# Split waits around attention's sums, and a pointwise product in fp16 halves

## What was changed

The wait for the division is split: pieces 0 to 2 wait for one division fewer than before, piece 3 for the same as before. The first sum of an image goes to a tile of its own, `first_sum`, and is copied into `simg` one step later, where the wait for the store now stands. In the depthwise stage ScalarE evicts both halves of a chunk as fp16, VectorE forms their low parts from PSUM and the high parts, and ScalarE stores both; `dw_d` holds two fp16 values for each fp32 one. The pointwise weights are split likewise, and its product is three fp16 products.

```diff
-    dw_d = nc.dram_tensor("dw_d", [C, NPAIR, NB, 128], F32, kind="Internal").ap()
+    dw_d = nc.dram_tensor("dw_d", [C, NPAIR, NB, 2, 128], F16, kind="Internal").ap()
...
             def chunk_out(i, t):          # ScalarE
                 act.wait_ge(dw_st[t % 2], i * 64 + (t // 2) * 32 + 32)
-                act.wait_ge(S["dw_mm"], (i * NLB + t) * 2 + 1 + NLB * 2)
-                s.activation(unreversed(dwout[t % 2][0]), unreversed(ps[:, 2 * t, :])[:, :, ::-1], ACT.Copy, scale=1.0 / WSCALE)\
-                    .then_inc(S["dw_eva"], 1)
-                act.wait_ge(S["dw_eva"], i * NLB + t + 1 + NLB)
-                chunk_store(act, i, t, 0)
-                act.wait_ge(S["dw_evd"], i * NLB + t + 1 + NLB)
-                chunk_store(act, i, t, 1)
+                for half in range(2):
+                    act.wait_ge(S["dw_mm"], (i * NLB + t) * 2 + 1 + half + NLB * 2)
+                    s.activation(dw_part(t, half, 0), dw_sums(t, half), ACT.Copy, scale=1.0 / WSCALE).then_inc(S["dw_eva"], 1)
+                for half in range(2):
+                    act.wait_ge(S["dw_evd"], (i * NLB + t) * 2 + 1 + half + 2 * NLB)
+                    chunk_store(act, i, t, half)
...
             def local_sum(n, m, q):       # VectorE
-                rows = simg[:, :, m * 4 + q + 2:m * 4 + q + 3]
+                rows = first_sum[:, :, :] if m == 0 and q == 0 else simg[:, :, m * 4 + q + 2:m * 4 + q + 3]
...
                             pair = b * NPAIR + (n - 2) * 4 + st
-                            if n == 2 and st == 0:
-                                dve.wait_ge(S["sum_st"], b * 16 + 16)
                             dve.wait_ge(S["lc_mm"], pair + 1)
...
+                            if n == 2 and st == 1:
+                                dve.wait_ge(S["sum_st"], b * 16 + 16)
+                                dve.wait_ge(S["lc_ev"], pair)
+                                v.tensor_copy(simg[:, :, 2:3], first_sum[:, :, :])
                             local_sum(pair, (n - 2) % NWR, st)
...
             def chunk_out(i, t):          # VectorE
-                dve.wait_ge(dw_st[t % 2], i * 64 + (t // 2) * 32 + 32)
-                dve.wait_ge(S["dw_mm"], (i * NLB + t) * 2 + 2 + NLB * 2)
-                v.tensor_scalar(unreversed(dwout[t % 2][1]), unreversed(ps[:, 2 * t + 1, :])[:, :, ::-1], 1.0 / WSCALE, None,
-                                ALU.mult).then_inc(S["dw_evd"], 1)
+                for half in range(2):
+                    dve.wait_ge(S["dw_eva"], (i * NLB + t) * 2 + 1 + half)
+                    v.scalar_tensor_tensor(out=dw_part(t, half, 1), in0=dw_sums(t, half), scalar=1.0 / WSCALE,
+                                           in1=dw_part(t, half, 0), op0=ALU.mult, op1=ALU.subtract).then_inc(S["dw_evd"], 1)
...
-                    pe.wait_ge(S["att_done"], it * 2 + 2 + u // (HP // 2))
+                    pe.wait_ge(S["att_done"], it * 2 + 1 + u // (HP // 2) + (3 in pieces))
...
-                    mm(ps[:, 2 + t % 2, :], wpw_f[:, :], dw_rows[p][:, t * 512:(t + 1) * 512], True, True)\
+                    dh, dl = (dw_rows[p][:, t * 512:(t + 1) * 512].bitcast(F16)
+                              .rearrange("p (r g x) -> p r g x", g=2, x=128)[:, :, g, :] for g in range(2))
+                    mm3(ps[:, 2 + t % 2, :], wpw_h[:, :], wpw_l[:, :], dh, dl)\
                         .then_inc(S["pw_mm"], 1)
```

More of the change, by code:

```diff
@@ L100, in build @@
         ps = ctx.enter_context(nc.psum_tensor("ps", [128, 8, 512], F32))
-        wpw_f = sb("wpw_f", [C, C])
+        wpw_h, wpw_l = sb("wpw_h", [C, C], F16), sb("wpw_l", [C, C], F16)
         wpre_h, wpre_l = sb("wpre_h", [C, C], F16), sb("wpre_l", [C, C], F16)
@@ L168, in build @@
         att_f = sb("att_f", [128, 4, NH, D])
+        first_sum = sb("first_sum", [128, C, 1])
         prep = att_f[:, :, :, :].rearrange("p a h d -> p (a h d)")
@@ L186, in build @@
         dwin_h, dwin_l = ([t[:, k * DWIN:(k + 1) * DWIN] for t in split_at] for k in range(2))
-        dwout = [[t[:, k * 512:(k + 1) * 512] for k in range(2)] for t in v_f]
+        dwout = [[t[:, k * 512:(k + 1) * 512].bitcast(F16).rearrange("p (c g x) -> p c g x", c=CH2, g=2) for k in range(2)]
+                 for t in v_f]
         wl_f = simg_flat[:, 0:4 * TAPS * LMAX]\
@@ L199, in build @@
         wqkv_f = probs[:, 1, 0:3 * C]
-        wpre_f = probs[:, 2, 0:C]
+        wpre_f, wpw_f = probs[:, 2, 0:C], probs[:, 2, C:2 * C]
         ones = probs[:, 3, 0:128]
@@ L254, in by_batch, with dw_part, dw_sums @@
             return t.rearrange("p (n b) -> p n b", b=NB)
-        def unreversed(t):
-            return t.rearrange("p (n x) -> p n x", x=W)
+        def dw_part(t, half, g):
+            return dwout[t % 2][half][:, :, g, :].rearrange("p c (a x) -> p c a x", x=W)
+        def dw_sums(t, half):
+            return ps[:, 2 * t + half, :].rearrange("p (c a x) -> p c a x", c=CH2, x=W)[:, :, :, ::-1]
         def chunk_store(eng, i, t, half):
-            dst = dw_d[bass.ds((i * NLB + t) * CH2, CH2), half * (NPAIR // 2):(half + 1) * (NPAIR // 2), :, :]
-            eng.dma_start(dst.rearrange("c r b x -> (r b) c x"), dwout[t % 2][half].rearrange("p (c x) -> p c x", c=CH2))\
+            dst = dw_d[bass.ds((i * NLB + t) * CH2, CH2), half * (NPAIR // 2):(half + 1) * (NPAIR // 2), :, :, :]
+            eng.dma_start(dst.rearrange("c r b g x -> (r b) c (g x)"), dwout[t % 2][half].rearrange("p c g x -> p c (g x)"))\
                 .then_inc(dw_st[t % 2], 16)
@@ L324, in load_dw @@
             def load_dw(b, p, c0=0, c1=C):
-                sp.dma_start(dw_rows[p][c0:c1, :].rearrange("p (r x) -> p r x", x=128),
-                             dw_d[c0:c1, :, bass.ds(b, 1), :].rearrange("c r o x -> c r (o x)")).then_inc(ld3_dw[p], 16)
+                sp.dma_start(dw_rows[p][c0:c1, :].bitcast(F16).rearrange("p (r x) -> p r x", x=256),
+                             dw_d[c0:c1, :, bass.ds(b, 1), :, :].rearrange("c r o g x -> c r (o g x)")).then_inc(ld3_dw[p], 16)
             def load_toep(i, t):
@@ L410, in _ @@
                 g.sem_inc(dw_st[p], 32)
-            g.sem_inc(S["dw_eva"], NLB)
-            g.sem_inc(S["dw_evd"], NLB)
+            g.sem_inc(S["dw_evd"], 2 * NLB)
             g.sem_inc(S["pw_mm"], 2)
@@ L697, in _ @@
             split16(own, v, wpre_h[:, :], wpre_l[:, :], wpre_f[:, :])
+            split16(own, v, wpw_h[:, :], wpw_l[:, :], wpw_f[:, :])
             split16(own, v, wqkv_h[:, :], wqkv_l[:, :], wqkv_f[:, :])
@@ L1218, in _ @@
                     for half in range(2):
-                        pe.wait_ge(S["dw_evd" if half else "dw_eva"], i * NLB + t + 1)
+                        pe.wait_ge(S["dw_evd"], (i * NLB + t) * 2 + 1 + half)
                         for c in range(CH2):
@@ L1262, in _ @@
             second_half(pe, second)
-PREP_DVE = 31
+PREP_DVE = 33
 def pool_matrices():
```

## The computation

```python
def _fwd(x, ...):                       # x = gn(input)
    local = bn(conv2d(x, w_pre), bn_pre)            # 1x1
    l1 = bn(conv2d(local[:, :43], w_l1, dilation=1), bn_l1)     # 3x3; l2, l3 alike, dilation 2 and 3
    local = jnp.concatenate([l1, l2, l3], axis=1)
    qkv = conv2d(x, w_qkv)                          # 1x1, 128 -> 384
    ...                                             # windows of 8x8, 16 heads of 8
    dots = jnp.einsum('whid,whjd->whij', q, k) * d ** (-0.5)
    attn = jax.nn.softmax(dots + bias[None], axis=-1)
    out = jnp.einsum('whij,whjd->whid', attn, v)
    ...
    out = avgpool(out, 8x1) + avgpool(out, 1x8) + local
    out = conv2d(pad(out), w_dw, pad=3, groups=C)   # depthwise 8x8
    return bn(conv2d(out, w_pw), bn_proj)           # pointwise 1x1
x = x + _fwd(gn(x), ...)
x = x + conv2d(gn(x), fake_quant_4bit(w), 3x3)
```

## The kernel as it stood

| | |
|---|---|
| time, median of 3 | 2352.33 us (2351.31 to 2356.57) |
| profiled execution | 2347.61 us, span 2345.8 us |
| TensorE busy | 2124.6 us, 91% |
| VectorE busy | 1578.8 us, 67% |
| ScalarE busy | 1382.1 us, 59% |
| mean granted TensorE clock | 0.98 |
| first stage, until about | 1780 us |
| depthwise stage, until about | 1996 us |

### Profiler output for the unedited kernel

How to read it: one execution, slowest core, us unless ns; L and a number is a source line. 1 busy time by engine, 2 the same in 40 slices (tenths; PEclk the granted TensorE clock), 3 DMA queues, 4 the chain that set the end, 5 groups by cost and what they waited for, 6 DMA issues and landing times.

```text
span 2345.8 us, 111743 instructions
## 1 busy us (share of the span) xinstructions
PE 2124.6 (91%) x49547; PEld 1625.0 (69%) x49547; DVE 1578.8 (67%) x3269; ACT 1382.1 (59%) x2305; POOL 1054.3 (45%) x941
## 2 busy tenths in 40 slices
PE   0599989998999999899989989998987999699999
PEld 0377777776777777777777767777777999244444
DVE  5667777776777777777777777776653443566674
ACT  0677777776777777678767777787742343011110
POOL 3255655564555555565556555555552334100000
PEclk9999999999999999999999999999999999799999
DMA  3100020002001000200010020001017999445441
GB/s 111 38 4 4 4 80 4 4 5 79 4 4 54 30 4 5 79 4 4 15 70 4 5 80 4 4 4 44 4 39 184 272 272 298 126 144 170 150 136 63
DMA packets 119592, 152.87 MB, mean 65 GB/s; under 512 B 6586, under 2 KB 106598, under 8 KB 114918
## 3 DMA queue, kind: packets, MB, share of 16 engines
q1 hardware_dynamic: 83424, 126.72, 17.4%
q10 hardware_dynamic: 35718, 19.51, 3.0%
HBM read 92.82 MB, written 50.77 MB: 61 GB/s over the span
## 4 chain that ended last, share of the span: by engine, by line
PE 52%; ACT 20%; DVE 12%; issue 8%; DMA 4%; POOL 1%; ACTq 0%; DVEq 0%; SPq 0%; POOLq 0%
PE ps L995 52%; ACT shared L606 9%; ACT v_h L570 4%; ACT kmh L575 4%; DVE v_l L766 4%; DMA sum_d<-simg 3%; DVE att_f L790 1%; DVE simg L807 1%; DVE simg L810 1%; ACT shared L588 1%; ACT kh L565 1%; DMA shared<-in_x 1%; DVE qm L772 1%; DVE rden L786 1%; DMA out_y<-shared 1%
## 5 line engine op out<-in xcount | busy, mean ns | idle before, releaser
L471 POOL TENSOR_TENSOR shared<-shared 128x512 f16<-128x512 f32 x512 | 593.0, 1160 | 734.9 <-ACT shared L606 734.8
L606 ACT ACTIVATE shared<-ps,shift 128x512 f32<-128x512 f32 (+1 forms) x1024 | 626.4, 687 | 379.8 <-PE ps L995 377.6
L995 PEld LDWEIGHTS ps<-wl,shared 128*128 128x128 f16 x9216 | 407.9, 101 | 55.4 <-issue 9.3
L995 PE MATMUL ps<-wl,shared 128*128 128x86 f16 (+1 forms) x9216 | 422.9, 206 | 9.5 <-DVE simg L810 6.1
L781 DVE TENSOR_REDUCE nmx<-ps 128x8 f16<-128x512 f32 x512 | 328.2, 682 | 24.3 <-PE ps L995 18.9
L995 PE MATMUL ps<-v_h,shared 128*128 128x36 f16 x4096 | 209.3, 179 | 91.2 <-DVE att_f L790 45.7
L484 POOL TENSOR_TENSOR shared<-shared,edge_s 128x512 f16<-128x512 f16 x256 | 267.1, 1065 | 0.0
L995 PE MATMUL ps<-shared,pool_s 128*128 128x256 f16 x2048 | 266.4, 273 | 0.0
L995 PE MATMUL ps<-shared,w1t 128*128 128x512 f16 x1152 | 259.5, 382 | 4.5 <-DVE shared L964 4.5
L995 PEld LDWEIGHTS ps<-qh,kmh 32*128 32x128 f16 x4096 | 179.5, 93 | 109.5 <-issue 109.5
L995 PEld LDWEIGHTS ps<-v_h,shared 128*128 128x128 f16 x4096 | 176.4, 96 | 113.4 <-DVE att_f L790 52.6
(11 more groups left out here) (150 smaller groups left out, 4294.3 us busy)
## 6 DMA issues: line engine op xcount, KB each, us to landing
x_s<-in_x SPq DMA_DIRECT2D x8, 2048.0 KB, 13.3
shared<-in_x SPq DMA_DIRECT2D x32, 512.0 KB, 3.8
out_y<-shared SPq DMA_DIRECT2D x32, 512.0 KB, 2.6
sum_d<-simg SPq DMA_DIRECT2D x7, 2304.0 KB, 8.9
shared<-sum_d SPq DMA_DIRECT2D x24, 504.0 KB, 4.2
dw_d<-v_h ACTq DMA_DIRECT2D x32, 256.0 KB, 7.3
dw_d<-v_l ACTq DMA_DIRECT2D x32, 256.0 KB, 7.1
shared<-dw_d SPq DMA_DIRECT2D x4, 2048.0 KB, 11.5
```

The lines of the kernel that those rows point to most:

```text
L471: g.tensor_tensor(probs_l[:, u % NPB, :], probs[:, u % NPB, :], probs_h[:, u % NPB, :], ALU.subtract)\
L606: ins = s.activation(t[:, u % NPB, :], ps[:, EXP_BANK + u % 2, :], ACT.Exp, bias=shift[:, 0:1])
L995: return nc.tensor.matmul(o, l, r, start=start, stop=stop, **kw)
```

## Forecast, written ahead of the run

TensorE was taken to bound the attention, depthwise and last stages. Gains of 31 + 8 + 7 us less 2 (copies), 3 (depthwise) and 1 (preparation) made 40 us less: 2312 us, 8 times in 10 between 2297 and 2330.

## Timing with the edit

Change in run time: -1.6%.

The changed kernel takes 2317.66 us (median of 4, 2316.0 to 2319.64) against 2354.45 us before: ratio 0.9843, 95% interval 0.9823 to 0.9863. The forecast was 2312 us.

A forecast was written before the change was run, and what follows sets the result against it.

The forecast's parts named there:

- The mechanism and its rank: Attention stage: TensorE's largest idle wait is the store of the finished sums, 4.49 us once per image, seven times.
- The store's term: Attention stage, seven stores: setting the first sum aside moves the wait some 6 us on, so 31 us go.
- the copies: Seven added copies of the set-aside first sum, about 0.3 us each, counted as 2 us of loss.
- The clock's term: After each store's idle time: granted clock 0.94 over 29 us loses 1.7 us, up to 12 us in seven images; 8 taken.
- The split of the division wait: Attention rows: almost no gain, since running pieces earlier only lengthens TensorE's second wait, 0.23 us for the local sum.
- The depthwise stage: Depthwise stage: VectorE's new low-half step costs about the slack before TensorE needs the input; 3 us of loss in 32 chunks.
- the slack of 0.8 us: Depthwise stage: a chunk's low part ends at 1888.26, TensorE needs it at 1889.06; the new step costs about as much.
- The third stage: Last stage: three fp16 products, 0.69 us, replace an fp32 one, 0.94 us; only each group's last is exposed; 7 us gained.

## Looking back

### Why the prediction was right, and where it missed

**The main cause: TensorE no longer stands idle until the finished sums are stored.** Once per image VectorE had waited 5.5 us on average for a store of 2304 KB to land, ahead of the division that lets TensorE go on, and TensorE stood idle for 3.56 to 4.59 us, seven times. With the first sum of the next image set aside and nothing else changed, the kernel took 2321.21 us, 0.9872 of before (0.9851 to 0.9894), while the whole change took 2317.66 us, 0.9843. VectorE's waits for the store fell from 38.4 to 0.2 us. The mechanism and its rank held, and the total (2312 us forecast) came close. Three of the terms did not hold, and a fourth came out near by luck.

**The store's term was too large: 31 us for the idle time and 8 us for the clock, less 2 us for the copies, against 30 us measured** (1.28 per cent of 2351 us). The forecast took the whole idle time, 4.5 us at each of seven stores, for the wait. A second reason lay beneath it: with the wait gone, TensorE was still idle for 3.03, 3.05, 2.52, 1.72, 1.45 and 1.87 us at six of the seven stores, so that of 30.2 us only 16.5 went. No semaphore event ends that idle time. It falls where the store and the load of the next image, 4.4 MB together, keep the DMA engines busy. At the seventh store, which no image load follows, the changed kernel shows no such wait. With six of the stores cut to an eighth, five of these waits went from 10.6 to 5.9 us together, and the kernel took 2312.8 us. The DMA view of the changed kernel shows, for 13 us at the first store and then for 100 us between stores, that code is loaded over the same engines (queue, kind, packets, MB, share):

```profile
q1 hardware_dynamic: 286, 4.44, 86.4%
q8 instruction: 2, 0.03, 0.9%
```

```profile
q8 instruction: 21, 0.34, 1.5%
```

Two blocks of code of 16 KB in 13 us there are one in 6.5 us, 21 in 100 us are one in 4.8 us. By the Trainium skill, "Runtime: NRT & Kernel Launch", section "Instruction fetch mechanics", each engine's sequencer fetches its code in 16 KiB blocks by a DMA queue of its own; the trace agrees on the size (362 packets on q8 are 5.93 MB, 16 KB each), and shows two such queues, not which engine has which. The reading that TensorE waits for such a block fits all of this, and the times bear it out: at each of the six waits a block had landed 1.28 to 1.55 us before TensorE went on, and at each of the seven waits of the kernel with small stores 1.24 to 1.49 us before. That is strong support and no proof: the profile does not name the engine that a block is for. Why the block comes late is open. With an eighth of the store the waits were nearly halved, but 1.32 us of them fell after the load had landed too, and a run without the image load was not made.

**The clock's term came out near by luck.** The forecast read 1.7 us lost after one store from a single window, took that as 12 us for seven images, and counted on 8 us back. Over the 30 us from each store on, the granted clock was 0.89 four times and 0.94 three times before, and 0.94 five times and 1.00 twice after. The shares lost, times 30 us, are 18.6 us before and 9.0 us after: 9.6 us back. So more had been lost than the one window showed, and half of it is still lost, since TensorE still stands idle. The clock fell to its lower level of 1.2 GHz (a granted clock of 0.50 over 2 us at 972 us of the changed kernel) at each of the seven longer idle times, and at five of the six shorter ones; not at the shortest, of 1.45 us. It fell at a few places without such a wait too (0.87 over 13 us from 480 us of the changed kernel). The idle time and the clock make 26 of the 30 us; the other 4 us are not traced to a cause.

**The split of the division wait brought almost nothing, as forecast.** Alone it gave 0.9983 of before (0.9967 to 1.0). TensorE's waits for the division fell from 45.7 to 3.4 us, and those for the local sum, which stands right behind it on VectorE, rose from 20.8 to 91.2 us. Of these some 23 us are the store's idle time, which the profile booked as "issue" before (39.2 us, here 16.3 us). A wait is worth something only as far as the next wait for the same engine comes later.

**The depthwise stage lost 12.1 us; the forecast allowed 3.** The step that failed is that the new operations only use up the slack of 0.8 us that the chunk's input had. They put VectorE's low part of that input later, as forecast, but there GpSimd's copy had already begun. Before, wherever the two overlapped, VectorE began first, but for one early chunk (low part 3.12 us there): its low part took 2.1 us and GpSimd's copies 2.4 and 2.5 us on average. After, GpSimd began first on two of four chunks: its copy took 2.0 us and VectorE's low part 3.0 us on average. TensorE waited for low parts for 9.1 us in all, 8.6 us of it for those two; the other 3.0 us of the 12.1 are booked as TensorE's busy time in the stage (219.51 against 216.55 us). Two runs show it. With GpSimd's copy held until VectorE's low part of the chunk before was done, and the order on ScalarE as in the changed kernel, the low part took 2.1 us in all four and the stage 217.57 us rather than 228.70. With ScalarE's high half moved ahead of its stores the stage took 216.29 us, as before the change (216.63). By the Trainium skill, "SBUF — State Buffer", section "SBUF: two separate sides", VectorE and GpSimd share a pair of ports as an exclusive lock, held for a whole instruction by whichever starts first, and a VectorE operation with two SBUF inputs contends with a GpSimd one that reads SBUF. The trace agrees in the main: this low part reads two tiles; one that began with 1.36 us of a copy to go took 1.1 us longer, and one with 1.9 us to go 1.7 us longer (3.82 us).

**The third stage gave 11.5 us; the forecast had 7.** It took only the last product of each group of three tiles as time that TensorE loses. Two fp32 products and the step to the next convolution took 1.71 us, two of three fp16 products each 1.29 us, so one saves 0.21 us. A group of three tiles went from 2.82 to 2.32 us, and the first group of an image, which waits for the image's load, from 4.25 to 3.55 us. That is 0.50 + 0.42 + 0.70 = 1.62 us per image and 11.3 us in seven: nearly all eight products of an image count, as VectorE's addition begins only when the first product of a group ends. With the depthwise loss this nearly cancels: the fp16 halves alone gave 0.9987 of before (0.9973 to 1.0001), no difference that is clear of noise.

So the total was close in part by luck, because the misses went both ways. The forecast had 40 us; 7 us of that were too much for the store, the depthwise loss was 9 us larger than allowed, and 4.5 us of the third stage and 2.2 us of a shorter wait before it were left out. That makes 31 us, near the 29.2 us between the two profiled spans; the medians lie 36.8 us apart, 7.6 us more, which is the spread of the executions and no step of the forecast.

### What to carry to other kernels

Ahead of counting an idle time as gained, ask what else would have held the engine then: here a second wait stood 0.8 us behind the division's, and idle time of up to 3 us that no semaphore ends lay beneath the store's wait. When an operation of VectorE with two SBUF inputs moves later, look at what GpSimd has begun by then, for here the one that started first kept its pace. A wait in an engine's own stream of instructions belongs behind the work that others need: moving two stores behind one activation on ScalarE took 12.4 us off a stage and brought the kernel from 2317.66 to 2307.0 us.

### What the runs showed of the hardware

- Of VectorE's two-input operation and GpSimd's copy the one that began first kept its time and the other grew: on average 2.1 and 2.4 to 2.5 us with VectorE first, 3.0 and 2.0 us with GpSimd first.
- TensorE stood idle for 1.5 to 3.1 us with no semaphore event to end it, six times, each time while 4.4 MB of store and load ran; with an eighth of the store, 0.6 to 1.8 us at five of these places. Each of these waits ended 1.2 to 1.6 us after a 16 KB packet of code had landed.
- An fp32 product of 512 columns cost 0.86 us and three fp16 products 0.65 us at the full clock, each taken as half of a pair with the step to what follows.
